# Final stage and routing of a two-layer attention and mixture-of-experts block: sums moved to VectorE, loads issued a stage earlier

**Profile.** How to read it: one execution, slowest core, us unless ns; L and a number is a source line. 1 busy time by engine, 2 the same in 40 slices (tenths; PEclk the granted TensorE clock), 3 DMA queues, 4 the chain that set the end, 5 groups by cost and what they waited for, 6 DMA issues and landing times. The chain is left out here.

```text
span 2423.7 us, 47436 instructions
## 1 busy us (share of the span) xinstructions
PE 2227.2 (92%) x13920; PEld 1915.5 (79%) x13920; DVE 1806.2 (75%) x3313; ACT 1568.9 (65%) x2815; POOL 467.3 (19%) x519
## 2 busy tenths in 40 slices
PE   8799899899998878999999999988889998997898
PEld 7688688687786768999999999986767777785676
DVE  6799899899997676767767767744458787884565
ACT  3399799798895326666666666643358787883343
POOL 1330030210001002100000000105023243333343
PEclk9999999999999989999999999998999999998898
DMA  7621222212114846666656666727565454545100
GB/s 277 212 77 35 70 73 56 66 41 63 39 42 134 273 155 224 240 210 234 239 208 234 241 210 235 243 98 242 202 176 131 108 128 120 133 105 172 69 18 18
DMA packets 228356, 354.63 MB, mean 146 GB/s; under 512 B 79095, under 2 KB 137100, under 8 KB 228158
## 3 DMA queue, kind: packets, MB, share of 16 engines
q1 hardware_dynamic: 211246, 310.97, 40.1%
q0 software_dynamic: 9232, 28.83, 3.6%
q10 hardware_dynamic: 7680, 12.59, 2.1%
HBM read 271.34 MB, written 76.62 MB: 144 GB/s over the span
## 5 line engine op out<-in xcount | busy, mean ns | idle before, releaser
L1030 DVE TENSOR_TENSOR a_pt_lo<-a_t,a_pt_hi 128x512 fp32r<-128x512 f32 x768 | 501.5, 685 | 99.7 <-ACT a_pt_hi L924 86.3
L924 ACT ACTIVATE a_pt_hi<-a_t 128x512 fp32r<-128x512 f32 x768 | 432.5, 599 | 131.2 <-PE a_t L841 76.7
L841 PE MATMUL a_t<-a_ident,a_p 128*128 128x128 f32 x3072 | 429.6, 278 | 31.2 <-DVE a_pt_lo L1030 26.8
L917 ACT ACTIVATE a_p<-a_s,a_nmax 128x1024 f32<-128x1024 f32 x384 | 429.1, 1118 | 42.6 <-DVE a_nmax L1022 33.1
L841 PEld LDWEIGHTS a_t<-a_ident,a_p 128*128 128x128 f32 x3072 | 357.2, 141 | 119.3 <-DVE a_pt_lo L1030 44.8
L1993 DVE TENSOR_TENSOR e_w_lo<-e_raw,e_w_hi 128x1024 fp32r<-128x1024 f32 x276 | 325.0, 1228 | 36.8 <-ACT e_w_hi L1888 36.7
L854 PE MATMUL a_o<-a_pt_hi,a_vz 128*128 128x512 f32 x768 | 340.0, 443 | 10.2 <-issue 8.4
L1022 DVE CUSTOM_DVE_ANT_0 a_s<-a_s,a_bias 128x1024 f32<-128x1024 f32 x256 | 313.2, 1224 | 5.4 <-PE a_s L830 4.1
L855 PE MATMUL a_o<-a_pt_lo,a_vz 128*128 128x512 f32 x768 | 305.1, 397 | 0.0
L1888 ACT ACTIVATE e_w_hi<-e_raw 128x1024 fp32r<-128x1024 f32 x276 | 276.1, 1086 | 28.7 <-DMA e_raw<-in_L_ffn_W_dram 15.8
L1778 PE MATMUL e_l<-e_h_hi,e_w_hi 128*128 128x256 f32 x1024 | 286.4, 280 | 0.0
(11 more groups left out here) (414 smaller groups left out, 4342.0 us busy)
## 6 DMA issues: line engine op xcount, KB each, us to landing
e_raw<-in_L_ffn_W_dram SPq DMA_DIRECT2D x276, 512.0 KB, 5.7
a_ks<-k1s SPq DMA_DIRECT2D x64, 256.0 KB, 3.9
a_ks<-k0s SPq DMA_DIRECT2D x192, 64.0 KB, 2.1
k1s<-r_k_hi SPq DMA_DIRECT2D x8, 1024.0 KB, 4.3
k1s<-r_k_lo SPq DMA_DIRECT2D x8, 1024.0 KB, 7.2
v1s<-g_v_st SPq DMA_DIRECT2D x8, 1024.0 KB, 5.2
a_qs<-q1s SPq DMA_DIRECT2D x64, 128.0 KB, 2.6
a_kl<-k1s SPq DMA_DIRECT2D x32, 256.0 KB, 4.4
```

The source lines that it names most:

```text
L841: ins = pe.transpose(t_ps[t % 2][:, u * P:(u + 1) * P], p[j % NP][:, u, t * P:(t + 1) * P], ident[:])
L917: act.activation(p[j % NP][:, t, :], s_ps[t % 2][:], ACT.Exp, bias=nmax[:, jb, t:t + 1], scale=-1.0, accum_out=sums[:, jb, t:t + 1]).then_ ...
L924: act.activation(pt_hi[t % NB4][:], t_ps[t % 2][:], ACT.Copy).then_inc(hi_moved.sem, 1)
L1030: dve.tensor_tensor(pt_lo[t % NB4][:], t_ps[t % 2][:], pt_hi[t % NB4][:].bitcast(F32), ALU.subtract).then_inc(lo_moved.sem, 1)
```

**Starting point.**

| what | us |
|---|---|
| median of 3 runs | 2427.39 |
| lowest and highest run | 2427.1, 2430.61 |
| the profiled execution's own time | 2425.47 |
| its span, first to last instruction | 2423.7 |
| PE busy | 2227.2 |
| DVE busy | 1806.2 |
| ACT busy | 1568.9 |
| POOL busy | 467.3 |

**Computes.**

```
x = x + tanh(g0) * attention0(layernorm(x), ctx)      # 16 heads of 16, masked softmax
x = x + tanh(g1) * experts0(layernorm(x))             # 8 MLPs 256-1024-1024-256, top 2 of 8 for each row
x = x + tanh(g2) * layernorm(attention1(layernorm(x), ctx) @ w_out) * gamma   # 8 heads of 64, a null key
x = x + tanh(g3) * experts1(layernorm(x))             # softmax(x @ Wg + bg), argmax % 8 picks one relu(x @ We + be)
```

**Modification.**

1. Final stage. Its first loads (both halves of the attention output of batch 0, the weights, gates and small rows) go to buffers that exist beside attention 1, and SP issues them in attention 1, behind its last loads there. x is still loaded in the stage. The sums and low parts of the attention output of batches 1 to 3 go from POOL to DVE, at other places of the order: batch 1 ahead of the loop, batch b+2 at the end of batch b; the high part on ACT moves with them. The zero products go from 44 and 32 to 12 and 24. The buffers have a `Space` of their own around the stage.
2. Routing. The high marks are made by two DVE comparisons of 128x640 with a broadcast operand, and POOL multiplies each by the rows' numbers; the low marks are made by four DVE comparisons of 128x1024. The zero products go from 36 to 28. SP loads the first expert's first six chunks once the tiles are known, and POOL gathers the first tile's rows once the list is made, both in the routing stage. The early buffers of routing lie in the ring `raw`, which now exists from attention 0 on.
3. Expert stage. It doesn't gather the first tile's rows or load the first six chunks. The zero products ahead of the first tile go from 24 to 4.

The diff, cut to its core:

```diff
 # route_first (was stage_route), now called from stage_experts
+    ring = LATER["ring"] = ExitStack()
+    raw = LATER["raw"] = [ring.enter_context(nc.sbuf_tensor(f"raw{i}", [P, HID], F32)) for i in range(RING)]
+    LATER["first_rows"] = ring.enter_context(nc.sbuf_tensor("first_rows", [P, TS, D], F32))
+        rows0, ot0, ot20, wk_raw = (raw[i][:].rearrange("p (a n) -> p a n", a=a) for i, a in enumerate((QT, KC, KC, KC)))
+        w_raw = raw[4][:, 0:KC * D].rearrange("p (a n) -> p a n", a=KC)
 # route, POOL
+            for k in range(TOP):
+                at = at_high[:, k * NB:(k + 1) * NB, :]
+                pool.wait_ge(split_at, k + 1)
+                pool.tensor_tensor(at, at.bitcast(F32), token[:].unsqueeze(2).broadcast_to([P, NB, SB]), ALU.mult
+                                   ).then_inc(token_at, 1)
+            pool.wait_ge(stored, 16 * (2 * B + 1))
+            pool.wait_ge(list_made, 1)
+            for i in range(TS):
+                pool.indirect_dma_start(LATER["first_rows"][:, i, :], None, xns, ...)
 # route, SP
+            sync.wait_ge(tiles_made, 1)
...
+            e0 = sync.value_load(tile_i[0:1, 0:1], min_val=0, max_val=E - 1)
+            for q in range(RING):
+                sync.dma_start(LATER["raw"][q][:], src).then_inc(LATER["raw_loaded"][q], 16)
 # route, PE
-            busy(pe, bank[0][:].rearrange("p a n -> p (a n)"), 36)
+            busy(pe, bank[0][:].rearrange("p a n -> p (a n)"), 28)
             for n in range(TOP * NB):
-                if n % 4 == 0:
-                    pe.wait_ge(marked, n // 4 + 1)
+                if n % NB == 0:
+                    pe.wait_ge(token_at, n // NB + 1)
+                if n % 8 == 0:
+                    pe.wait_ge(marked, n // 8 + 1)
 # route, DVE
-            for n in range(TOP * NB):
-                k, t = n // NB, n % NB
-                dve.tensor_scalar(at_low[:, n, :], iota_p[:], low_f[:, k, t:t + 1], None, ALU.is_equal)
-                ins = dve.tensor_scalar(at_high[:, n, :], iota_b[:], high_f[:, k, t:t + 1], token[:, t:t + 1],
-                                        ALU.is_equal, ALU.mult)
+            for k in range(TOP):
+                dve.tensor_tensor(at_high[:, k * NB:(k + 1) * NB, :], iota_b[:].unsqueeze(1).broadcast_to([P, NB, SB]),
+                                  high_f[:, k, :].unsqueeze(2).broadcast_to([P, NB, SB]), ALU.is_equal
+                                  ).then_inc(split_at, 1)
+            for n in range(0, TOP * NB, 8):
+                dve.tensor_tensor(at_low[:, n:n + 8, :], iota_p[:].unsqueeze(1).broadcast_to([P, 8, P]),
+                                  flat_low[:, n:n + 8].unsqueeze(2).broadcast_to([P, 8, P]), ALU.is_equal
+                                  ).then_inc(marked, 1)
 # stage_experts
-            gather(0)
-            for q in range(CH):
+            for q in range(RING, CH):
                 load_chunk(0, e0, q)
-            busy(pe, first_bank, 24)
+            busy(pe, first_bank, 4)
             turn_rows(0, 0)
             busy(pe, first_bank, 8)
 # stage_final
+    with Space(nc, "f_first") as early:
...
+        def ahead(sync):
+            for piece, to in enumerate((ot0, ot20)):
+                sync.dma_start(to[:], o1s[0, piece].rearrange("(c p) t -> p c t", p=P)).then_inc(o_begun, 16)
+            load_w(0)
+            load_w(1)
...
+            load_w(2)
+            load_w(3)
+        attend(*LATER["a1"], ahead)
+        finish_rows(...)
 # finish_rows (the old stage), POOL
-            add(1)
             for b in range(B):
-                if b + 1 < B:
-                    low(b + 1)
-                total_of(b, 0)
-                if b + 2 < B:
-                    add(b + 2)
-                for s in range(1, QT):
+                for s in range(QT):
                     total_of(b, s)
 # PE
-            busy(pe, ex[3][:].rearrange("p a n -> p (a n)"), 44)
+            busy(pe, ex[3][:].rearrange("p a n -> p (a n)"), 12)
             project(0)
-            busy(pe, ex[3][:].rearrange("p a n -> p (a n)"), 32)
+            busy(pe, ex[3][:].rearrange("p a n -> p (a n)"), 24)
 # ACT: output_high(b) waits for the sum and for projected >= b, then copies ot to ot_hi
             turned_high(0)
+            output_high(1)
             for b in range(B):
-                if more: (wait for the sum, copy ot to ot_hi)
...
                 if more:
                     turned_high(b + 1)
+                if b + 2 < B:
+                    output_high(b + 2)
                 parts(b, 3)
 # DVE: output_whole(b) adds ot2 to ot, output_low(b) subtracts ot_hi from ot
             rows_low(0)
+            output_whole(1)
+            output_low(1)
...
                     rows_low(b + 1)
+                if b + 2 < B:
+                    output_whole(b + 2)
                 accumulate(b, 3)
+                if b + 2 < B:
+                    output_low(b + 2)
                 merge(b, 2)
```

More of the change, by code:

```diff
@@ L1629, in stage_experts @@
         ROUNDS = HALVES
-        raw = [sp.sb(f"raw{i}", [P, HID]) for i in range(RING)]
+        raw, raw_loaded, rows_loaded = LATER["raw"], LATER["raw_loaded"], LATER["first_loaded"]
+        sp.sems += raw_loaded + [rows_loaded]
         w_hi, w_lo = sp.sb("w_hi", [P, CH, HID], F32R), sp.sb("w_lo", [P, CH, HID], F32R)
@@ L1634, in stage_experts @@
         b2_row, ones = sp.sb("b2_row", [2, HID], F32R), sp.sb("ones", [2, P], F32R)
-        rows = sp.sb("rows", [P, TS, D])
+        rows = LATER["first_rows"]
         x_hi, x_lo = sp.sb("x_hi", [P, KC, T], F32R), sp.sb("x_lo", [P, KC, T], F32R)
@@ L1650, in stage_experts @@
         made = sp.sem("made")
[L1651 removed]
         split_hi, split = sp.sem("split_hi"), Count(sp.sem("split"), RING)
[L1653 to L1654 removed]
+        b1_loaded, b2_loaded, b3_loaded = (sp.sem(n) for n in ("b1_loaded", "b2_loaded", "b3_loaded"))
         x_turned, x_hi_ready, x_ready = sp.sem("x_turned"), sp.sem("x_hi_ready"), sp.sem("x_ready")
@@ L2460, in stage_final @@
 def stage_final(nc, x2s, o1s, wo, out_gamma, gates, gate2, wg, bg, we, be, out):
-    with Space(nc, "f") as sp:
+    with Space(nc, "f_first") as early:
         OC = I1 // P
@@ L2471, in stage_final @@
             pieces.append((WE + c * EW, EW, we[:, c * P:(c + 1) * P, :].rearrange("e p n -> p e n"), E))
+        w_raw = [early.sb(f"w_raw{i}", [P, piece[1]]) for i, piece in enumerate(pieces)]
+        g_raw, gamma_row = early.sb("g_raw", [P, 2]), early.sb("gamma_row", [P, D])
+        be_sb, bg_raw = early.sb("be_sb", [E, D]), early.sb("bg_raw", [1, D])
+        ot0, ot20 = early.sb("ot0", [P, OC, NT]), early.sb("ot2_0", [P, OC, NT])
+        w_loaded = [early.sem(f"w_loaded{i}") for i in range(len(pieces))]
@@ L2472, in stage_final, with finish_rows @@
+        attend(*LATER["a1"], ahead)
+        finish_rows(nc, x2s, o1s, out, pieces, w_raw, g_raw, gamma_row, be_sb, bg_raw, ot0, ot20, w_loaded, loaded,
+                    o_begun)
+def finish_rows(nc, x2s, o1s, out, pieces, w_raw, g_raw, gamma_row, be_sb, bg_raw, ot0, ot20, w_loaded, loaded,
+                o_begun):
+    with Space(nc, "f") as sp:
+        OC = I1 // P
+        EW = E * D
+        WN = OC * D + KC * D + KC * EW
+        WO, WG, WE = 0, OC * D, OC * D + KC * D
         EH = E // 2
-        w_raw = [sp.sb(f"w_raw{i}", [P, piece[1]]) for i, piece in enumerate(pieces)]
@@ L2480, in stage_final @@
         xin = sp.sb("xin", [P, B, QT, D])
-        ot = [sp.sb(f"ot{i}", [P, OC, NT]) for i in range(2)]
-        ot2 = [sp.sb(f"ot2_{i}", [P, OC, NT]) for i in range(2)]
+        ot, ot2 = [ot0, sp.sb("ot1", [P, OC, NT])], [ot20, sp.sb("ot2_1", [P, OC, NT])]
         ot_hi, ot_lo = sp.sb("ot_hi", [P, OC, NT], F32R), sp.sb("ot_lo", [P, OC, NT], F32R)
@@ L2697, in turned_high, with output_high @@
                     act.activation(t_hi[b % 2][:, c, :], tp[c][:], ACT.Copy).then_inc(t_hi_ready, 1)
+            def output_high(b):
+                act.wait_ge(o_next, b)
+                act.wait_ge(projected, b)
+                act.activation(ot_hi[:], ot[b % 2][:], ACT.Copy).then_inc(o_hi_ready, 1)
             def parts(b, s):
@@ L2732, in _ @@
             turned_high(0)
+            output_high(1)
             for b in range(B):
                 more = b + 1 < B
-                if more:
-                    act.wait_ge(o_whole, OF + b + 1)
-                    act.wait_ge(projected, b + 1)
-                    act.activation(ot_hi[:], ot[(b + 1) % 2][:], ACT.Copy).then_inc(o_hi_ready, 1)
                 act.wait_ge(max_ready, b + 1)
```

74 lines of the change are left out of this document (39 added, 35 removed).

**After the run.** New time over old: 0.9905, so faster.

| what | before | after |
|---|---|---|
| median, us | 2427.24 (4 runs) | 2406.10 (4 runs) |
| lowest and highest, us | 2427.02, 2430.61 | 2402.39, 2408.35 |
| profiled execution, its span | 2425.47, 2423.7 | 2406.8, 2405.0 |
| PE busy | 2227.2 | 2212.1 |
| POOL busy | 467.3 | 438.3 |

The ratio of the two kernels' times is put at 0.9905, 95% interval 0.9891 to 0.9920, a gain of 23 us; the two medians of the table stand at 0.9913, a gain of 21 us. So the change is faster by under one per cent. The forecast was 2404.5, and it holds.

A forecast was written before the change was run, and what follows sets the result against it. PE, busy for 2227 of 2424 us, was taken as the bound, with savings where it has no real work. The terms summed to -22.9 us, so 2404.5 us for the median, with 2396 to 2412 for 8 in 10.

The forecast's parts named there:

- Marks: Routing: DVE and POOL take turns on the new marks, PE stays at its low clock; 2.1 us saved.
- Rows gathered before the barrier: End of routing: two indirect DMAs now stand between list and barrier; 2.4 us added.
- Start of the expert stage: Expert stage: earlier identity and four zero products bring turn and first gelu forward; 8.3 us saved, lower bound 4.5.
- Final stage, loads: Final stage's start: loads land before attention 1 ends, so DVE and POOL begin at once; 8.4 us saved.
- Clock of the first projection: Final stage: with fewer zero products the projection runs partly at the low clock; 1.0 us added, 3.6 if all low.
- The residual's stall: Final stage: the addition to x no longer overlaps a POOL addition; 4.3 us saved.
- Clock at the gates: Final stage: PE stands still for less time before the turn; 1.0 us saved, up to 5.8 if the clock stays up.
- Batches: Final stage, batches 0 and 1: POOL's addition no longer stalls DVE and PE; 3.2 us saved, bounds 0 and 5.8.
- One more `Space`: End of the kernel: one more exit; 1.0 us added.
- the stall comes back elsewhere: Rival, 10 in 100: DVE's sums in batches 0 and 1 meet POOL's additions of the parts; 2409.5 us.
- the third rival: Rival, 10 in 100: the clock stays up at the gates and the marks aren't blocked; 2395 us.
- The second rival: Rival, 12 in 100: late rows, stores and loads hindering each other, or an all-low first projection; 2411 to 2413 us.

The follow-up runs named there:

- The multiplication on ACT: Changed kernel with ACT instead of POOL multiplying the high marks by the rows' numbers, 40 instead of 28 zero products ahead: 2401.15 us, ratio 0.9875.
- The experiment on the gates: Changed kernel with 42 instead of 24 zero products before the final stage's turn and 8 more before the gates: 2399.52 us, ratio 0.9865.

**Why the prediction was right, point by point.**

- **Marks: right in size and in mechanism.** Forecast −2.1, measured −2.4. DVE and POOL took turns, and PE ran at the low clock (1.86 us for eight blocks; forecast 1.8, first group at 896.5, and it was 896.54). The multiplication on ACT shows both halves. POOL's two took 3.97 us with their waits; the forecast had 2.8, and it didn't matter, since PE set the end.
- **Rows gathered before the barrier: the mis-sized term.** Forecast +2.4, the two issues and nothing else. From the list's copy to the next stage's first instruction it was 2.26 us before and is 6.88 now: +4.6. The issues took 2.37 us as they did before. The missing 2.2 us have two parts. The first issue begins 1.06 us after the copy's start, 0.86 after its end, a handover from DVE to POOL that the forecast left out. And behind the second issue 3.45 us pass to the next stage, where 2.06 passed behind the copy before (2.10 with the gathers behind the barrier). Why the barrier is 1.4 us longer when POOL's indirect DMAs stand just ahead of it was not taken apart.
- **Start of the expert stage: exact.** 19.73 to 11.41 us, −8.3. The rows were never late: PE's turn follows the zero products without a pause. (The lower bound given for this term is a slip: rows late by 4.5 us would leave 3.8 saved, not 4.5.) With the seam, though, the three edits give −3.7 where −5.9 was forecast, and the gather in its old place would have given −5.9.
- **Final stage, loads: right.** Forecast 8.4; taking the early loads away costs 8.2 for the landing and 1.5 in all else.
- **Clock of the first projection: forecast +1.0, came to about nothing.** From its first product to DVE's first statistics 7.6 us passed (2217.20 to 2224.75), and 7.9 before (2227.26 to 2235.14): it ran at the high clock. (39 products at 0.1 us each are 3.9 us, not the 3.6 of the prediction's bound.) **Clock at the gates: forecast −1.0, nothing came** (0.50 in both). The two cancelled. So did others: the seam came out 2.2 us worse than forecast, the batches 1.2 better, the new `Space` 0.6 and the marks 0.3. That the pieces add up to −23.0 where −22.9 was forecast is in part luck.
- **The residual's stall: right in size, wrong in cause.** The prediction gave the 4.3 us to the move of POOL's addition to DVE. The kernels with one of the two edits have no stall either way: with POOL's sums and early loads f_xin takes 1.67 us, with DVE's sums and late loads also 1.67. Either edit is enough, and they can't be counted twice. The prediction priced it once, so its sum is not hurt. But 4.3 us was one draw: 4.3, 2.1 and 4.0 in three profiles of the old stage.
- **Batches: −3.2 forecast, −4.4 measured,** of which the sums' move is 2.8 (two waits of 1.6 us of PE). The rest of 1.6 was not tried by itself. **One more `Space`: +1.0 forecast, +0.4 measured.**
- **DVE's new work hides, as said.** It does meet POOL, which the rival "the stall comes back elsewhere" had asked for. Timeline of the kernel after, end of batch 0:

```profile
2285.00 2.28 DVE L2831 TENSOR_TENSOR f_ot_lo<-f_first_ot,f_ot_hi 128x2048 fp32r<-128x2048 f32 x1
2286.40 2.03 POOL L2593 TENSOR_TENSOR f_part<-f_part 128x512 f32<-128x512 f32 x1 [6.60 <-ACT f_part L2751]
2287.20 1.51 DVE L2907 TENSOR_TENSOR f_acc<-f_acc,f_part 128x256 f32<-128x256 f32 x1
```

  POOL's 1.30 us addition took 2.03 and DVE's merge 1.51 instead of 0.43, and no wait of PE for the expert sums is left in the batches. This is what the Trainium skill's page "SBUF — State Buffer", section "Who interferes with whom", says of two SBUF inputs against GpSimd; the trace agrees in the blocking, and the slack of the earlier trace rows covers it.
- **The rivals.** The rows were not late, the loads landed in attention 1, the clock did not stay up, and it did not stay down: it is 0.92 in the window from 2250 to 2251 and 1.00 from 2250.2 to 2252, 3 us behind the choice. It fell once more, to 0.50 from 2264 to 2267. The experiment on the gates shows that the third rival's 4.8 us were there to be had (5.4 measured), but not with 24 zero products. The second rival's gain of 14 to 16 us needs late rows and a slow first projection together (22.9 − 4.5 − 2.6 = 15.8); either alone, as its “or” has it, leaves 18 to 20.
- **What the forecast left out:** the first gelu to the gather stage became 2.0 us shorter. Over all profiles it is 709.3 to 710.4 us with the old routing and 705.3 to 709.9 with the new one. Whether the early weight loads do this stays open.

**What to carry to other kernels.**

When data is brought forward, look again at the warm-up work that filled the wait: the whole gain from the list to the experts' first gelu and over a third of that in the final stage hung on fewer zero products, and at the gates it took more of them. An indirect DMA issued just ahead of a barrier cost more here than its issue; leave it behind the barrier if its landing is covered there. And before a stall is priced, ask whether its place is fixed: where it hangs on when a load lands, a second profile of the kernel before tells more than a finer reading of the first.

**What the runs showed of the hardware.**

- Behind two indirect DMAs of POOL the barrier took 3.45 us; behind the list's copy alone it took 2.06. From the copy to the next stage it was 4.6 us more than before for 2.4 us of issues.
- The clock stood at 0.50 with PE fully busy: in the kernel with the old zero products from 2243.2 to 2255.2, after PE had been idle for 2.38 us before the turn at 2238.58. In the warm one, where zero products ran up to it, it stayed at 1.00.
- A DVE instruction of four columns took 4.15 us beside POOL's 4.59 us addition.
- The same program's gather stage took 132.7 and 136.2 us in two executions, with the clock's mean at 0.91 and 0.88; over fourteen profiles of all kernels it took 132.7 to 140.2.
